# A causal rope attention ordered anew over one PSUM pool, with one more row group's front inside the routed feed-forward

## The chip, the core and the metric

One core of a Trainium2 chip runs the whole program. The core has five engines with queues of their own: PE (TensorE, matrix multiplies into PSUM), DVE (VectorE), ACT (ScalarE), POOL (GpSimd) and SP (SyncE, which here only issues DMAs). They order themselves by semaphores. PSUM has eight banks of 128 partitions by 512 float32 values. The metric is the device time of one execution in microseconds (us).

## The reference, cut to what matters

Two layers act on x, 2048 rows of 256. The first layer is

```python
h = layernorm(x) * (1 + ca) + sa
q, k, v = h @ wq.T, h @ wk.T, h @ wv.T          # 16 heads of 16, rope on q and k
attn = softmax(where(causal, -inf, q @ k.T / 4)) # 2048 x 2048 for each head
x = x + ga * ((attn @ v) @ wo.T)
h = layernorm(x) * (1 + cb) + sb
x = x + gb * routed_ffn(h)                       # base product plus 2 of 16 low-rank experts
```

The second layer (a decaying linear attention and a ternary feed-forward) follows and is not touched.

## The kernel before, in words

The stages are Python functions that follow each other, each in a block that ends with all engines meeting: `modulation`, `rope_front` (q, k, v), `rope_attention`, `routed_ffn`, `decay_layer`, `ternary_ffn`.

**Attention.** The 16 heads make 4 groups of 4, the 2048 rows 4 query groups `cq` of 512. A step is one head group with one query group: 16 steps, the last head group in the order cq 3, 2, 1, 0 (`STEPS`). Each step needs two passes over the scores. The first finds the row maxima: PE multiplies a tile of 128 queries by up to 512 keys for two heads at once in two halves of the array (`score_piece`, L981), adds the causal mask on diagonal pieces (L991), and DVE reduces each head's bank of the pair by itself (`reduce_piece`, L900, two instructions of up to 512 columns). There are 320 such pieces, 640 reductions. POOL splits the negated maxima, PE transposes them (L1000, `shift`), ACT copies them out (L946) and SP writes them by DMA as two further rows of the query stack. The second pass is by 160 blocks of 128 keys: PE makes transposed scores for two heads at a time (`scores`, L1015), ACT takes the exponential (L955), POOL cuts the diagonal (L879), and PE multiplies by the values into bank 7 (`values`, L1033, a block usually in two half-blocks; each is four heads, recorded as eight instructions). At the end of a step ACT copies the sums (L963), PE transposes them (L1043, `turn`) and DVE divides (L913, L915). `prob` holds four blocks.

**Banks.** Banks 0 to 3 (`PM`) go round among maxima (two), `shift` and `turn` (one each) and the fronts (two); banks 4 to 6 (`ST`) go round among the exponentials' scores. `take_bank` waits for the reader of the bank's last use.

**The order.** Every engine walks through one list, made at build time by `attention_order`: it takes at each point the entry with the highest urgency among those that can start within 0.15 us, by estimated costs (`Plan`). Where PE would be idle or thinly used, a maxima pair is multiplied again into the same banks (`again`, from `spare` and `lacking` with `WINDOW` and `DENSE`). These repeats change nothing but PE's activity.

**Fronts.** A front takes one query group from attention to the feed-forward: `lift` (8 transposes, L349), `take_lifted` (DVE, L358), `project` (16 matmuls with wo, L365), `add_rows` (DVE, L379 to L403: gate, add to x, statistics, a root by four Newton rounds, normalize), `turn` (8 transposes, L412) and `modulate` (DVE, L419). Three of the four (`FRONTS = 3`, for cq 3, 2 and 1) lie in the attention's list; the fourth (cq 0) is done at the beginning of `routed_ffn`.

**Routed feed-forward.** It walks over 16 row tiles i = 4n + t. For a tile PE turns the weighted expert inputs (`turn`, L1162), makes the next tile's base product (L1153) and expands (L1171); DVE weighs (L1308), takes the result (L1317) and adds it to x (L1323); ACT copies (L1222). Once for each of the four groups come `hidden` (PE L1131, ACT sigmoid L1210, DVE L1266), `logits` (PE L1142, L1143), `choose` (DVE, L1271 to L1288) and `weigh`. Ahead of time come the next layer's norms (`ahead.moments` L1399, `normalize` L1416, `turn_rows` L1426). POOL adds a bias to x for each group (L1250). The last front's `lift` and `project` stand ahead of the tiles, its `add_rows` just before tile 0, its `turn` and `modulate` at tile 1.

## Time and profile before

| what | us |
|---|---|
| median of 3 runs (1539.4 to 1554.39) | 1550.95 |
| the profiled execution | 1540.23 |
| its span, first to last instruction | 1538.2 |
| attention, first maxima pair to the end of its last front | 111.4 to 593.4 |
| routed feed-forward | 594 to 695 |

PE has a mean granted clock of 0.956 of full speed. In the profile a row of the windows view gives each engine's busy time in a stretch, with the number of its instructions in brackets, then the granted clock, the DMA share and GB/s. A row of the lines view ends in busy time and mean duration of one, then idle time before the group and what ended it. A row of the timeline is start, duration, engine, line, what is written from what, the count merged, and in brackets the idle time before it. PE's matmuls overlap, so its busy time is no measure of its load; the steps from start to start are.

### The profile page before, as it was taken

To read this page: it belongs to the slowest core of one execution; us is meant where nothing else is said; L and a number is where in the kernel's file an instruction comes from. 1 tells how busy PE (TensorE), PEld (TensorE's weight loads), DVE (VectorE), ACT (ScalarE), POOL (GpSimd) and SP (SyncE) were. 2 spreads that over 40 slices of the span, in tenths; PEclk is the share of its full clock that TensorE was granted. 3 is DMA by queue.
4 is the path that set the end of the run, shared out by engine and by line. 5 is a ranking of instruction groups with operands and counts; after the bars stand their busy time and mean duration, and the time that the engine had idled before them with its cause. 6 is when DMAs were issued, how large, how long until landed. Compare 5 with 4: busy or idle time off the path is not lost. (4 is left out here: it accounts for less than half of the span.)

```text
span 1538.2 us, 27794 instructions
## 1 busy us (share of the span) xinstructions
PE 1428.0 (93%) x10514; PEld 1065.6 (69%) x10514; DVE 976.0 (63%) x1917; ACT 751.0 (49%) x1444; POOL 426.6 (28%) x378
## 2 busy tenths in 40 slices
PE   3789999999999996888999999999999999998897
PEld 1456554444444443557999998988899898997686
DVE  5787888888998745763535454452666747457453
ACT  1122547778777771144454535354453434333463
POOL 3100000101000012012534426152452615344352
PEclk8896989999999997899999999999999999999899
DMA  4154100301100001002000101001010111102000
GB/s 172 55 172 134 32 2 2 84 3 33 53 2 2 3 1 58 1 1 90 8 32 14 49 14 50 4 18 42 29 62 20 34 39 35 52 1 82 29 28 28
DMA packets 32116, 60.39 MB, mean 39 GB/s; under 512 B 6259, under 2 KB 16244, under 8 KB 29940
## 3 DMA queue, kind: packets, MB, share of 16 engines
q1 hardware_dynamic: 31988, 58.64, 11.5%
q8 instruction: 85, 1.39, 0.4%
q14 instruction: 43, 0.35, 0.1%
HBM read 42.63 MB, written 15.73 MB: 38 GB/s over the span
## 5 line engine op out<-in xcount | busy, mean ns | idle before, releaser
L900 DVE TENSOR_REDUCE ra_pm<-psum 128x1 f32<-128x512 f32 (+3 forms) x640 | 347.3, 605 | 52.1 <-PE psum L991 30.0
L955 ACT ACTIVATE ra_prob<-psum 128x512 f32<-128x512 f32 (+3 forms) x640 | 304.1, 532 | 113.9 <-PE psum L1015 109.1
L981 PE MATMUL psum<-kst,qst 48*128 48x512 f32 (+3 forms) x894 | 168.3, 420 | 7.1 <-DVE ra_pm L900 6.2
L1033 PE MATMUL psum<-ra_prob,vg 128*32 128x256 f32 (+2 forms) x2176 | 173.3, 395 | 1.0 <-POOL ra_prob L879 0.5
L94 PE MATMUL psum<-h1h,ahead_wh 128*128 128x512 f32 x384 | 161.5, 421 | 4.8 <-PEq L70 4.8
L1015 PE MATMUL psum<-qst,kst 50*128 50x512 f32 (+3 forms) x640 | 156.8, 447 | 2.5 <-ACT ra_prob L955 2.1
L96 PE MATMUL psum<-h1h,ahead_wl 128*128 128x512 f32 x384 | 152.5, 397 | 0.0
L95 PE MATMUL psum<-h1l,ahead_wh 128*128 128x512 f32 x384 | 151.7, 395 | 0.0
L1015 PEld LDWEIGHTS psum<-qst,kst 50*128 50x128 f32 x640 | 73.0, 189 | 88.9 <-ACT ra_prob L955 77.2
L981 PEld LDWEIGHTS psum<-kst,qst 48*128 48x128 f32 x894 | 90.3, 206 | 58.5 <-DVE ra_pm L900 40.6
L2024 DVE TENSOR_TENSOR x<-x,psum 128x512 f32<-128x512 f32 x56 | 38.2, 686 | 140.3 <-PE psum L96 140.3
L1917 POOL TENSOR_TENSOR da_ssum<-da_ssum,fe_upd 128x512 f32<-128x512 f32 x64 | 85.5, 1336 | 125.8 <-ACT fe_upd L1670 125.8
L1920 POOL TENSOR_TENSOR da_ogl<-fe_xn,da_ogh 128x512 fp32r<-128x512 f32 x64 | 84.3, 1318 | 118.7 <-ACT da_ogh L1682 118.7
L1655 ACT ACTIVATE v_all<-psum 128x512 f32<-128x512 f32 x128 | 76.2, 598 | 79.2 <-PE psum L96 79.1
L879 POOL TENSOR_SCALAR_AFFINE_SELECT ra_prob<-ra_prob 128x512 f32<-128x512 f32 x64 | 40.8, 638 | 223.8 <-ACT ra_prob L955 223.7
L1655 ACT ACTIVATE ahead_h<-psum 128x512 f32<-128x512 f32 x64 | 38.2, 597 | 129.3 <-PE psum L96 129.3
L1789 PE MATMUL psum<-ahead_xn,attn 128*128 128x128 f32 x512 | 96.8, 276 | 2.7 <-DVE ahead_xn L1997 2.7
L2015 DVE TENSOR_TENSOR fe_xn<-fe_aT,ahead_h 128x512 f32<-128x512 f32 x64 | 60.5, 946 | 55.3 <-ACT fe_aT L1666 27.2
L1792 PE MATMUL psum<-da_qd,da_state 128*128 128x128 f32 x480 | 92.8, 275 | 0.0
L1655 ACT ACTIVATE attn<-psum 128x512 f32<-128x512 f32 x64 | 38.3, 598 | 106.1 <-PE psum L96 106.0
L1906 POOL TENSOR_TENSOR da_qd<-v_all,ahead_qdec 128x512 f32<-128x512 f32 x64 | 82.1, 1289 | 27.0 <-ACT v_all L1655 16.5
L1976 DVE TENSOR_SCALAR da_ktok<-psum,ahead_kbdec 128x512 f32<-128x512 f32 x64 | 47.9, 748 | 65.0 <-PE psum L1753 65.0
(243 smaller groups left out, 3115.7 us busy)
## 6 DMA issues: line engine op xcount, KB each, us to landing
qk_parts<-part SPq DMA_DIRECT2D x16, 512.0 KB, 4.4
ahead_raw<-in_wpair SPq DMA_DIRECT2D x8, 1024.0 KB, 5.4
kst<-qk_parts SPq DMA_DIRECT2D x96, 64.0 KB, 2.3
qst<-qk_parts SPq DMA_DIRECT2D x96, 64.0 KB, 2.3
mod_wm<-in_wmod SPq DMA_DIRECT2D x2, 1536.0 KB, 7.7
ternary<-da_tout SPq DMA_DIRECT2D x24, 128.0 KB, 1.9
fe_wo<-in_wo SPq DMA_DIRECT2D x9, 256.0 KB, 2.9
x<-in_x SPq DMA_DIRECT2D x1, 2048.0 KB, 13.6
```

Of the source, the lines that this page charges most:

```text
L94: nc.tensor.matmul(out, a[0], b[0], start=start, stop=False)
L95: nc.tensor.matmul(out, a[0], b[1], start=False, stop=False)
L96: return nc.tensor.matmul(out, a[1], b[0], start=False, stop=stop)
L900: nc.vector.tensor_reduce(pm[:, s % 2, t, 2 * pr + hh, p:p + 1], PM[(at + hh) % MB][:, 0:w], AX.X, ALU.max).then_inc(sem["red"], 1)
L955: nc.scalar.activation(prob[:, b % NB, h, off:GN], ST[e % SB][:, off:GN], ACT.Exp, scale=float(DK) ** -0.5).then_inc(sem["exp"], 1)
L981: last = nc.tensor.matmul(out[hh][:, 0:w], qst[on, gi % 2, pr, cq * GN + t * P:cq * GN + (t + 1) * P], kst[on, gi % 2, pr, p * GN:p * GN + ...
L1015: nc.tensor.matmul(ST[(e + hh) % SB][:, off:GN], kst[on, gi % 2, pr, kb * P:(kb + 1) * P], qst[on, gi % 2, pr, cq * GN + off:(cq + 1) * GN ...
L1033: last = nc.tensor.matmul(AV[h * VW:(h + 1) * VW, on], vg[:, gi % 2, kb, h, :], prob[:, b % NB, h, on], start=(kb == 0), stop=(kb == GT * ...
L1655: nc.scalar.activation(dst, src, f, scale=scale).then_inc(sem["evac"], 1)
L1789: last = nc.tensor.matmul(out, v[:, b, h * D1:(h + 1) * D1], smask[:, n % 2, t, :], start=True, stop=(b == 0))
L1792: last = nc.tensor.matmul(out, state[:, b, :], qd[:, b * P:(b + 1) * P], start=False, stop=True)
L1917: nc.gpsimd.tensor_tensor(ssum[:, cols(j)], ssum[:, cols(j)], sq[:, n % 2, :], ALU.add).then_inc(sem["ssum"], 1)
```

## The change

It replaces the planner, the way banks are given, the reduction of a maxima pair, and the place of the third front; in the feed-forward it moves `hidden`, `logits`, `choose`, `shares` and `sigmoid` of the later groups to later tiles. The core of the diff:

```diff
-MB, SB = 4, 3
+POOL = 7
-WINDOW, DENSE = 3.4, 0.8
-FRONTS = 3
+FRONTS = 2
+SWITCH, MASKS, SEEN, FREE, TURN, ROWS, CUT, LOAD = 0.09, 0.14, 0.3, 0.1, 0.45, 3.2, 1.0, 30.0
+SECOND_LOAD, PARTS = 70.0, 4.0
+WINDOW, DENSE = 3.4, 0.65
+BEAM = 250
+LIFT, PROJECT, NORM = 0.95, 3.6, 9.5
+pair = lambda w: 0.012 + 0.437e-3 * w
+reduce_pair = lambda w: 0.1 + 2.02e-3 * w
+exp_one = lambda w: 0.065 + 0.84e-3 * w
+values_of = lambda w: 0.03 + 1.68e-3 * w
...
+def doubles(s):
+    b = min((0, 2, 4), key=lambda i: max(s.free[i], s.free[i + 1], s.pe))
+    return b, b + 1
+def singles(s):
+    return sorted(range(POOL), key=lambda i: (max(s.free[i], s.pe), -s.free[i ^ 1] if i < POOL - 1 else -1e9))
...
+def promise(s):
...
+    return max(*ends, late) + 0.5 * sum(ends)
...
+def attention_order():
...
+        for s in beam:
+            for _, _, new in moves(s):
+                place = new[3:8] + new[8:12]
+                worth = promise(new)
+                if place not in best or worth < best[place][0]:
+                    best[place] = (worth, new)
+        beam = [new for _, new in sorted(best.values(), key=lambda x: x[0])[:BEAM]]
...
+def repeated(s, kinds):
...
+            length = pair(MAXIMA[s.m][1][3])
+            idle = step(new, kinds[i + 1])[1] - new.pe if i + 1 < len(kinds) else 0.0
+            spare = int(min(idle, s.dve - new.pe - SEEN) / length)
+            dense = sum(b - max(a, new.pe - WINDOW) for a, b in streams if b > new.pe - WINDOW)
+            lacking = round((DENSE * WINDOW - dense - length) / length) if at > WINDOW else 0
+            again = max(0, min(4, spare), min(2, lacking))
...
+        def take_banks(pe, n):
+            due = {}
+            for b in order[n][-1]:
+                if (n, b) in freed:
+                    reader, count = freed[n, b]
+                    due[reader] = max(count, due.get(reader, 0))
+            for reader, count in due.items():
+                pe.wait_ge(reader, count)
+            return [bank[b] for b in order[n][-1]]
...
-                    for hh in range(2):
-                        v.wait_ge(sem["pm"], 2 * n + hh + 1)
-                        nc.vector.tensor_reduce(pm[:, s % 2, t, 2 * pr + hh, p:p + 1], PM[(at + hh) % MB][:, 0:w], AX.X,
-                                                ALU.max).then_inc(sem["red"], 1)
+                    v.wait_ge(sem["pm"], 2 * n + 2)
+                    nc.vector.tensor_reduce(pm[:, s % 2, t, 2 * pr:2 * pr + 2, p],
+                                            bank.whole[:, banks[0]:banks[0] + 2, 0:w], AX.X,
+                                            ALU.max).then_inc(sem["red"], 1)
```

The new planner keeps up to 250 partial orders at each length, each with the estimated times of PE, DVE, ACT and every bank; maxima and fronts take an aligned pair of banks 0 to 5, an exponential any two of the seven, preferably neighbours. A half-block of values may now be followed by any entry, as before. `FRONT_STEP` names the steps whose `norm` the two fronts wait for.

In `routed_ffn` (PE's stream; DVE's and ACT's follow it):

```diff
-        FIRST = GROUPS - 1
+        FIRST, SECOND = FRONTS, FRONTS + 1
...
-                    if t == 0 and n + 1 < GROUPS:
+                    if t == 0 and 0 < n < GROUPS - 1:
+                        hidden(n + 1)
+                    if t == 1 and n + 1 < GROUPS:
                         logits(n + 1)
-                    if t == 2 and n + 2 < GROUPS:
-                        hidden(n + 2)
                     if i == 1:
                         feed.turn(pe, FIRST, ROWS)
+                    if i == 2:
+                        pe.wait_ge(feed.sem["mod"], KD * SECOND)
+                        feed.lift(pe, SECOND, ROWS)
+                    if i == 3:
+                        feed.project(pe, SECOND, ROWS)
+                    if i == 5:
+                        feed.turn(pe, SECOND, ROWS)
                     if t == 3 and 0 < n < GROUPS:
+                        if n == 1:
+                            pe.wait_ge(feed.sem["mod"], KD * GROUPS)
                         ahead.turn_rows(pe, n - 1, ROWS)
...
-                    if n == FIRST:
-                        gp.wait_ge(feed.sem["xn"], GROUPS)
+                    if n >= FIRST:
+                        gp.wait_ge(feed.sem["xn"], n + 1)
...
+                    if i == 2:
+                        feed.take_lifted(v, SECOND, ROWS)
+                    if i == 3:
+                        feed.add_rows(v, SECOND, ROWS)
+                    if i == 5:
+                        feed.modulate(v, SECOND, ROWS)
```

On DVE `choose(n + 1)` moves from t = 0 to t = 1 and `hidden` to t = 0 of the group before; on ACT `sigmoid(n + 1)` stands at t = 0 and `shares(n + 1)` at t = 2. The front that was the third of the attention (cq 1) is now FIRST, at the beginning; the one for cq 0 is SECOND.

## Rows read from the trace of the kernel before

**Rows 1.** Windows: us, PE, PEld, DVE, ACT, POOL busy (instructions), PEclk, DMA, GB/s

```profile
112.00:150.00 38.00, 34.65 (x251) 21.96 (x248) 28.71 (x59) 9.14 (x20) 3.39 (x8) 0.69 0.42 131
...
300.00:500.00 200.00, 198.35 (x2040) 90.70 (x2032) 179.35 (x337) 158.66 (x325) 19.07 (x39) 1.00 0.07 18
112.00:523.00 411.00, 401.48 (x3957) 198.32 (x3953) 356.35 (x681) 281.03 (x585) 41.19 (x84) 0.95 0.12 34
523.00:594.00 71.00, 58.99 (x484) 32.59 (x482) 36.99 (x113) 39.20 (x88) 8.25 (x14) 0.95 0.00 1
594.00:695.00 101.00, 85.23 (x298) 50.12 (x298) 64.21 (x208) 28.19 (x52) 18.25 (x10) 0.85 0.07 23
```

**Rows 2.** Waits, 112 to 523 us: line <- releaser: us in total, times, longest

```profile
PEld psum L1015 <- ACT ra_prob L955: 65.3, 162, 0.8
PEld psum L981 <- DVE ra_pm L900: 40.6, 97, 1.2
...
DVE ra_pm L900 <- PE psum L991: 30.0, 53, 2.8
```

**Rows 3.** Lines by shape, whole span; the last as the page merges them

```profile
L900 DVE TENSOR_REDUCE ra_pm<-psum 128x1 f32<-128x512 f32 x448 | 278.1, 684 | 24.1 <-PE psum L981 19.9 <-PE psum L991 2.8
...
L900 DVE TENSOR_REDUCE ra_pm<-psum 128x1 f32<-128x128 f32 x64 | 15.3, 285 | 12.6 <-PE psum L991 12.6
...
L981 PE MATMUL psum<-kst,qst 48*128 48x512 f32 (+3 forms) x894 | 168.3, 420 | 7.1 <-DVE ra_pm L900 6.2
```

**Rows 4.** Timeline of DVE, two reductions one behind the other

```profile
117.39 1.29 DVE L900 TENSOR_REDUCE ra_pm<-psum 128x1 f32<-128x512 f32 x2 [0.95 <-PE psum L991]
```

**Rows 5.** Timeline of PE in the middle and in the tail of the attention

```profile
352.42 0.50 PE L1015 MATMUL psum<-qst,kst 50*128 50x512 f32 x2
352.85 0.64 PE L1033 MATMUL psum<-ra_prob,vg 128*32 128x256 f32 x8
353.42 0.73 PE L981 MATMUL psum<-kst,qst 48*128 48x512 f32 x4
...
530.45 1.07 PE L1033 MATMUL psum<-ra_prob,vg 128*32 128x256 f32 x16
```

**Rows 6.** Timeline of the attention's end, PE and DVE

```profile
577.64 3.72 PE L365 MATMUL psum<-fe_wo,fe_aT 128*128 128x256 f32 x16
...
582.85 0.66 PE L1043 MATMUL psum<-ident,ra_sums 128*128 128x128 f32 x4 [0.70 <-ACT ra_sums L963]
...
589.86 0.42 DVE L915 TENSOR_TENSOR attn<-psum,ra_rec 128x256 f32<-128x256 f32 x1
591.86 1.53 DVE L419 TENSOR_SCALAR v_all<-psum,mods 128x512 f32<-128x512 f32 x2 [1.58 <-PE psum L412]
```

**Rows 7.** Timeline of the feed-forward, engines mixed

```profile
598.37 1.28 DVE L358 COPY fe_aT<-psum 128x512 f32<-128x512 f32 x2
...
617.24 1.27 DVE L379 TENSOR_TENSOR fe_upd<-psum,gates 128x512 f32<-128x512 f32 x2
...
621.43 0.39 PE L1142 MATMUL psum<-ff_rw,ff_r 64*128 64x16 f32 x2
...
624.69 1.38 DVE L403 TENSOR_SCALAR fe_xn<-x,fe_mv,fe_rstd 128x256 f32<-128x256 f32 x4
...
626.46 0.69 PE L1162 MATMUL psum<-ident,ff_wxa 128*128 128x128 f32 x2 [2.39 <-DVE ff_wxa L1308]
...
626.94 3.62 PE L1153 MATMUL psum<-ff_wbase,v_all 128*128 128x512 f32 x4
...
631.66 1.04 PE L412 MATMUL psum<-ident,fe_xn 128*128 128x128 f32 x8
...
632.76 1.88 PE L1153 MATMUL psum<-ff_wbase,v_all 128*128 128x512 f32 x4
...
635.43 1.93 PE L1131 MATMUL psum<-v_all,ff_rw 128*64 128x512 f32 x4
...
641.27 1.41 DVE L1399 BATCH_NORM_STATS2 ahead_stats<-x 128x6 f32<-128x256 f32 x4
```

More of the change, by code:

```diff
@@ L11 @@
+import collections
+import itertools
 from contextlib import ExitStack
@@ L747, in attention_order @@
[L747 to L757 removed]
+BLOCKS = [(s, kb) for s, (_, cq) in enumerate(STEPS) for kb in range(GT * (cq + 1))]
@@ new lines, with put @@
+EXP_ACT = rest([2 * exp_one(w) for w in WIDTHS for _ in range(2)])
+VALUES_PE = rest([sum(values_of(w) for w in halves(b)) + 2 * SWITCH for b in range(len(BLOCKS))])
+State = collections.namedtuple("State", "pe dve act kind half m e b shifted summed turned front free av ready part row "
+                                        "sums normed done front_at order")
+def put(free, *pairs):
+    free = list(free)
+    for bank, until in pairs:
+        free[bank] = until
+    return tuple(free)
+def doubles(s):
+    b = min((0, 2, 4), key=lambda i: max(s.free[i], s.free[i + 1], s.pe))
+    return b, b + 1
@@ new lines, in repeated @@
+def repeated(s, kinds):
+    streams = []
+    step = lambda s, kind, again=0: next(m for m in moves(s, again) if m[0] == kind)
+    for i, kind in enumerate(kinds):
+        _, at, new = step(s, kind)
+        if kind == "max":
+            length = pair(MAXIMA[s.m][1][3])
[4 more added lines that the diff above has]
+            again = max(0, min(4, spare), min(2, lacking))
+            _, at, new = step(s, kind, again)
+        streams = streams[-20:] + [(at, new.pe)]
+        s = new
+    out = []
+    link = s.order
+    while link:
+        link, entry = link
+        out.append(entry)
+    return out[::-1]
@@ L976, in score_piece @@
                                 pe.wait_ge(stacks.sem[f"c{j}"], CHUNK_LOADS)
-                    out = [take_bank(pe, at + hh) for hh in range(2)]
                     for n in range(again + 1):
```

378 lines of the change are left out of this document (166 added, 212 removed).

## The prediction

> **What bounds the kernel now.** I read the windows first. Attention takes 482 us (111.4 to 593.4) and has two parts: from 112 to 523 DVE still has maxima to find, from 523 on only exponentials, values and fronts are left. In the first part DVE is busy 356.35 of 411 us (87%), ACT 281.03 (68%); in the 71 us of the second DVE 36.99 and ACT 39.20 [rows 1]. The reader is to see that no engine is full over the whole: DVE has 393 us of work, ACT 320. In the calm stretch from 300 to 500 DVE reaches 179.35 of 200, 90%, at a granted clock of 1.00, which is the 2.4 GHz level [rows 1].
>
> PE's busy time says little since matmuls overlap, so I add up starts. A score pair of 512 columns costs 0.23 us (four instructions take 0.73, two 0.50), a half-block of values 0.43 (16 instructions 1.07, eight 0.64); a lone pair between other kinds holds PE 0.43, from 352.42 to 352.85, and a lone half-block 0.57, from 352.85 to 353.42 [rows 5]. 640 pairs of all widths make about 126 us, the values 117, masks 18, transposes 17, three fronts 17, changes of kind about 50 (272 half-blocks, nearly each alone, so some 500 changes by 0.1). Of the 894 maxima matmuls 254 are repeats [rows 3]: 127 pairs, 29 us. Together 374 of the 482 us; 108 are waiting.
>
> Then the waits: PE's weight loads wait 65.3 us for ACT to free an exponential's bank and 40.6 us for DVE to free a maxima bank, while DVE waits 30.0 us for PE's masks [rows 2]. Three engines, each with 320 to 393 us of work, hold each other up in one fixed order with split banks. That, not one full engine, is the 482 us. The feed-forward's 101 us belong to PE and DVE in turns [rows 1].
>
> **The change part by part.** *Paired maxima.* A reduction of 512 columns lasts 684 ns, one of 128 lasts 285 [rows 3]: 1.04 ns a column, 152 ns fixed. Two in a row take 1.29 us [rows 4], so the second starts 0.606 after the first and 0.078 of each lies under the next. One instruction of 1024 columns then lasts 0.285 + 896 x 0.00104 = 1.216 and holds DVE 1.138, where two hold it 1.212. That saves 0.074, and 320 x 0.074 = 24 us of DVE. The trace has no reduction over two banks. Bounds: 320 x 0.152 = 49 us if the whole fixed part goes, and a loss of 40 us if both banks coming free together doubles PE's 40.6 us of waiting; I take 24, by the row of two in a row. The reduction now also waits for the second head, but the two heads' matmuls run together, two in 0.50 [rows 5].
>
> The Trainium skill (VectorE: DVE Perf Modes, "The TRN2 errata") gives a DVE instruction that reads PSUM a fixed 120 cycles at 0.96 GHz beside one per element, 125 ns. By that the pairs would save 320 x 0.125 = 40 us instead of 24, an estimate from that page; the rows show half of the fixed part hidden by the next instruction, so the sum keeps 24.
>
> *Seven banks in one pool, a searched order.* This removes no work except repeats (PE 29 us, off the path wherever they only filled idle time) and some changes of kind. What it can do is raise DVE's share. DVE's work in the first part falls from 356 to 332. The first 38 us (28.71 busy, clock 0.69 [rows 1]) stay: the pipeline fills, and the next head group's keys are not there. The other 328 us of work took 373 us, 88%. Less 24 it is 304. How well the new order runs no row shows. Bounds: 88% as now (345 us) and 97% (313); I take 93%, a little above the 90% of the calm stretch, because most of PE's 106 us of bank waits fall on banks of one kind while the other kind may be free: 327 us. First part 38 + 327 = 365 us instead of 411.
>
> The new waits are PE's: an exponential pair now waits for both banks before its first head, not bank by bank. Behind it in PE's queue stand values and maxima that could run, and DVE and ACT wait for those. Its price is inside the 88 to 97%. SP's loads and POOL's cuts keep their places in the list and move only with it.
>
> *The third front leaves attention.* Its `project` takes 3.72 us of PE amid the last values; after the last `turn` at 582.85 the stage still waits for that front's DVE chain until 591.86 + 1.53, while the last division, 0.7 us of DVE right behind the `turn`, is held until 589.86 [rows 6]. Without it attention would end near 584.4: 9 us, and about 2 of the 3.72, so 11. The second part is 71 - 11 = 60; exponentials that keep pace with the maxima (ACT had 39.20 us of them left, at 68% before) can take more off. Bounds 0 and 24, I take 12: 48 us. Attention is then 365 + 48 = 413, and **69 us** shorter.
>
> *The front inside the tiles.* This costs. PE gets `lift` and `turn` at 1.04 each and `project` at 3.72 [rows 6, 7]: 5.8. `project` stands behind tile 3; DVE then holds `add_rows`. Of its length from 617.24 to 626.07 (8.8 us [rows 7]) about 8.4 come after `project`'s last half; `moments` (1.8 from 641.27 on) and the weighing (0.4) follow. PE has turn, base product, expansion and `hidden` to do meanwhile: 0.4 + 1.88 + 0.9 + 1.93 [rows 7]: 5.1. It stands still for 10.6 - 5.1 = 5.5 us. `logits` (2.5 us from 621.43) lay under the first front's `add_rows`, after which PE still waited 2.39 for the weighing [rows 7]; moved to tile 1 it is uncovered: 2.5. Sum 5.8 + 5.5 + 2.5 = **14 us**. The DVE steps `take_lifted` (1.28) and `modulate` (1.53) lie beside PE's base products. After such a standstill the base products run at half pace (3.62 against 1.88 [rows 7]), 3.5 us over two tiles if it happens again; if DVE's idle third takes more of it, the price is 8. Bounds 8 and 22.
>
> The waits for `mod` ahead of `lift` and `turn_rows` cost nothing: `modulate` is one or two tiles earlier on DVE. POOL's bias waits for the fronts' `xn`; behind it stand the next layer's signs and low parts, first wanted at tile 7, and the rows it adds to are wanted at tiles 8 and 12. The order of `sigmoid` and `shares` on ACT changes which tile pays for a table load, not the path. The weights, loads and later layers stay.
>
> **Sum.** -69 + 14 = -55 on the profiled execution's 1540.23 (2.0 of it around the span): 1485. That execution lies 10.7 below the median of the runs, 1550.95, which spread from 1539.4 to 1554.39; runs of the changed kernel may do the same, so I add 4 and say **1489**.
>
> **The rivals.** *The search does better* (the 97%, 313 + 38, and a second part of 36): attention 387, -95 + 14 gives 1459, with the spread 1463. For it: 106 us of bank waits to take. Against it: estimates meet a chip whose costs vary, and DVE, PE and ACT would all have to run near full.
>
> *Only the pairs and the tail pay* (88%: 345 + 38 + 60 = 443): -39 + 14 gives 1515, with the spread 1519. For it: a fixed order with estimated costs is what the kernel has already.
>
> *The feed-forward eats it*: 88% as above, no gain from the tail's 11 (the front was hidden under exponentials) and the full 22: -28 + 22 gives 1534, up to 1545 with the spread, no measurable change (about 1% is what a measurement of this kernel can tell). Against it: PE's 6 us of idling at the end are in the rows.
>
> *PE's clock falls, slower than before.* Between 112 and 150 the granted clock is 0.69, in the middle 1.00 with repeats in the list [rows 1, 3]. The new constants ask for fewer repeats and the order packs work differently. PE's own work without repeats, third front and some changes of kind is about 325 us at 2.4 GHz; of today's 108 us of waiting I leave 60. At mean clock c the stage takes 325/c + 60. It equals 482 - 14 at c = 0.80: below that the kernel is not faster. At 0.70 it is 524, 42 longer, and with 14 the kernel takes 1596. For it: the 0.69, and that the 1.00 was read with 254 repeats in the stream. Against it: when DVE moves faster PE has real work where repeats stood.
> The Trainium skill (TensorE: Matmul & The Clock Gate, "A second HAM failure mode: psum-queue depth-cycling") tells of a matmul stream that cycles through banks with small pauses and swings between the two clock levels although its median matmul is at the full one. The trace shows 1.00 over 200 us with such pauses, so this case speaks against it so far.
>
> **How the numbers follow.** Forecast 1489: 0.50. Better search 1463: 0.20. Pairs and tail alone 1519: 0.15. Eaten, 1534 to 1545: 0.08. Clock, above 1560: 0.07. The first three are faster by over 1% (below 1535): 0.85; same 0.08; slower 0.07. The range leaves out the clock, most of the eaten case and the far end of the better search: 1452 to 1532. The likeliest case alone, with 8 to 22 for the feed-forward and 91 to 95% for DVE: 1478 to 1501.
>
> **What would show it.** Right: 320 reductions of 1024 columns or less, near 1.2 us each; DVE over 90% busy from 150 us to the last maxima; last maxima near 477, attention's end near 525, the feed-forward 115 us long with a PE standstill of 4 to 8 us behind `project`; far fewer repeats; granted clock 0.9 or more. Wrong: a pair at 1.29 or more, waits for banks as long as before, PE's clock below 0.85 in the attention, or a feed-forward over 125 us.

## The result and the profile after

The changed kernel takes 1533.7 us (median of 20 runs, 1525.36 to 1547.84) beside 1549.18 (20 runs, 1536.61 to 1554.39) for the one before: ratio 0.9921, 95% interval 0.9893 to 0.9948. That is 0.8% less, within 1%. The forecast was 1489, its range 1452 to 1532. Ratios here and below are of runs at most 1.5% above the fastest of their kernel (one of twelve is left out with the joined reductions alone, three of six with the wider search), medians of all runs.

The profiled execution of the changed kernel took 1542.02 us (span 1540.3, mean granted clock 0.947), the one of before 1540.23 (clock 0.956). The one lies in the upper half of its spread, the other in the lower. Over the 20 runs of the changed kernel the time falls by 12.7 us for each 0.01 of mean clock (correlation -0.98). So a stage is to be read with its clock, which the windows view gives. The stages begin at the first reduction, at the end of the last reduction, at the start of the feed-forward and at PE's start on the next layer:

| profiled run | first part | tail | attention | feed-forward | after it |
|---|---|---|---|---|---|
| before | 411.6 | 71.0 | 482.6 | 101.0 | 842.7 |
| forecast | 365 | 48 | 413 | 115 | as before |
| after | 425.2 | 38.1 | 463.3 | 123.4 | 842.1 |

The forecast for a profiled execution was 1485, and this one took 57 more. The table splits the miss: 60 too long in the first part, 10 too short in the tail, 8 too long in the feed-forward. The windows view of the changed kernel, beside [rows 1]; columns as there:

```profile
112.00:150.00 38.00, 32.81 (x326) 19.82 (x322) 31.61 (x35) 11.98 (x26) 3.38 (x8) 0.90 0.47 147
150.00:200.00 50.00, 49.08 (x314) 23.97 (x314) 31.28 (x31) 22.23 (x46) 2.96 (x6) 0.56 0.09 25
300.00:500.00 200.00, 196.97 (x2082) 93.01 (x2080) 174.75 (x186) 156.53 (x325) 19.10 (x39) 0.99 0.07 19
112.00:537.00 425.00, 411.34 (x4098) 201.71 (x4093) 338.18 (x363) 292.16 (x619) 43.03 (x88) 0.92 0.11 33
537.00:575.00 38.00, 30.66 (x295) 17.80 (x294) 24.31 (x75) 21.37 (x54) 7.88 (x11) 0.96 0.01 2
575.00:698.00 123.00, 96.68 (x330) 58.09 (x328) 71.64 (x242) 29.83 (x53) 18.30 (x11) 0.82 0.06 18
```

Read the third column of busy times: DVE has 338.18 us to do before the last maximum, 18 less than before. The joined reductions were to save 24. But its share fell, from 87% to 80% over the whole part and from 90% to 87% in the calm stretch. And 150 to 200 us has a clock of 0.56: nearly all of it lies at the lower level, 1.2 GHz.

The lines view of the changed kernel, the reductions by shape and PE's maxima products as the page merges them:

```profile
L940 DVE TENSOR_REDUCE ra_pm<-psum 128x2 f32<-128x1024 f32 x224 | 265.9, 1222 | 64.0 <-PE psum L1019 44.8 <-PE psum L1029 17.4
...
L1019 PE MATMUL psum<-kst,qst 48*128 48x512 f32 (+3 forms) x882 | 165.1, 429 | 3.4 <-DVE ra_pm L940 1.9
```

A joined reduction of 1024 columns lasts 1222 ns; 1216 was worked out from [rows 3]. The saved time stands again at the row's end: DVE's idle time before the widest reductions was 24.1 us [rows 3] and is 64.0. The repeats hardly fell, 882 matmuls against 894. The waits view, 112 to 537 us, beside [rows 2]:

```profile
DVE ra_pm L940 <- PE psum L1019: 44.8, 60, 3.8
PEld psum L1049 <- ACT ra_prob L995: 41.5, 95, 1.7
DVE ra_pm L940 <- PE psum L1029: 36.7, 38, 15.5
PEld psum L1019 <- DVE ra_pm L940: 36.4, 86, 0.8
```

The pool did take a third of PE's wait for ACT away (65.3 to 41.5). What took its place is DVE waiting for PE. And the place where the clock falls, in PE's timeline:

```profile
140.51 0.43 PE L1067 MATMUL psum<-ra_prob,vg 128*32 128x128 f32 x8
143.55 0.79 PE L1049 MATMUL psum<-qst,kst 50*128 50x512 f32 x2 [2.61 <-DMA qst<-ra_srow]
144.11 1.51 PE L1019 MATMUL psum<-kst,qst 48*128 48x512 f32 x6
145.39 1.09 PE L1049 MATMUL psum<-qst,kst 50*128 50x512 f32 x4
```

PE waits 2.61 us for the DMA that brings the second step's shift rows. From 143 to 193 us the granted clock is 0.50.

### The profile page after: what moved, and what is told of

Same layout as the page of the kernel before. It is cut to its first block and busy times, and to the rows that moved or that the text cites. A ratio compares the mean times of both kernels' runs of the same rounds, so it can differ in the third digit from the quotient of the medians.

```text
span 1540.3 us, 27228 instructions
## 1 busy us (share of the span) xinstructions
PE 1420.1 (92%) x10502; PEld 1062.1 (69%) x10502; DVE 948.6 (62%) x1597; ACT 746.0 (48%) x1445; POOL 428.0 (28%) x378
## 5 line engine op out<-in xcount | busy, mean ns | idle before, releaser
L940 DVE TENSOR_REDUCE ra_pm<-psum 128x2 f32<-128x1024 f32 (+3 forms) x320 | 327.1, 1062 | 84.4 <-PE psum L1019 44.8
L995 ACT ACTIVATE ra_prob<-psum 128x512 f32<-128x512 f32 (+3 forms) x640 | 297.0, 546 | 121.1 <-PE psum L1049 116.7
L1019 PE MATMUL psum<-kst,qst 48*128 48x512 f32 (+3 forms) x882 | 165.1, 429 | 3.4 <-DVE ra_pm L940 1.9
L1049 PE MATMUL psum<-qst,kst 50*128 50x512 f32 (+3 forms) x640 | 135.3, 440 | 9.6 <-DMA qst<-ra_srow 6.0
L1019 PEld LDWEIGHTS psum<-kst,qst 48*128 48x128 f32 x882 | 84.0, 202 | 75.0 <-DVE ra_pm L940 36.4
L1049 PEld LDWEIGHTS psum<-qst,kst 50*128 50x128 f32 x640 | 62.7, 196 | 68.7 <-ACT ra_prob L995 43.9
L1067 PEld LDWEIGHTS psum<-ra_prob,vg 128*32 128x32 f32 x2176 | 49.3, 111 | 67.3 <-ACT ra_prob L995 29.6
L2061 DVE TENSOR_TENSOR fe_xn<-fe_aT,ahead_h 128x512 f32<-128x512 f32 x64 | 57.2, 893 | 56.8 <-ACT fe_aT L1712 27.6
```

What stands on the lines that cost most here:

```text
L940: nc.vector.tensor_reduce(pm[:, s % 2, t, 2 * pr:2 * pr + 2, p], bank.whole[:, banks[0]:banks[0] + 2, 0:w], AX.X, ALU.max).then_inc(sem["r ...
L995: nc.scalar.activation(prob[:, b % NB, h, off:GN], bank[entry[-1][h % 2]][:, off:GN], ACT.Exp, scale=float(DK) ** -0.5).then_inc(sem["exp" ...
L1019: last = nc.tensor.matmul(out[hh][:, 0:w], qst[on, gi % 2, pr, cq * GN + t * P:cq * GN + (t + 1) * P], kst[on, gi % 2, pr, p * GN:p * GN + ...
L1049: nc.tensor.matmul(out[hh][:, off:GN], kst[on, gi % 2, pr, kb * P:(kb + 1) * P], qst[on, gi % 2, pr, cq * GN + off:(cq + 1) * GN], start=T ...
L1067: last = nc.tensor.matmul(AV[h * VW:(h + 1) * VW, on], vg[:, gi % 2, kb, h, :], prob[:, b % NB, h, on], start=(kb == 0), stop=(kb == GT * ...
```

## The experiments

Eighteen runs, in the order in which they settle the terms. "First part" and "attention" are read from their profiles as in the table, one execution each.

**One part of the change at a time.** Joined reductions in the order of before, for the 218 of 320 pieces whose two banks are neighbours:

```diff
+                    if joined[n]:
+                        v.wait_ge(sem["pm"], 2 * n + 2)
+                        nc.vector.tensor_reduce(pm[:, s % 2, t, 2 * pr:2 * pr + 2, p],
+                                                bank.whole[:, at % MB:at % MB + 2, 0:w], AX.X,
+                                                ALU.max).then_inc(sem["red"], 1)
```

> The kernel before with its own order and bank rounds; only the reductions of a maxima pair are joined where the two banks are neighbours (218 of 320 pairs; the others fall on the last and the first bank of the round). If DVE sets the pace of the maxima (the prediction's step), 218 x 0.074 = 16 us less than before. If PE's stream in its fixed order sets it, DVE's saving comes back as DVE waiting: 0 to 5 us less, and DVE's idle time before the reductions grows by what its busy time loses.

Measured 1564.4 us, 1.0099 (1.0063 to 1.0136): 1% slower, which neither theory had. DVE's work before the last maximum is 347.18 us, 9 less, and the part is 15 longer. Both kernels reduce the same 320 pieces in the same order, so they can be compared piece by piece. Windows of this run, the second from the end of the 101st piece to that of the last:

```profile
175.00:222.00 47.00, 45.56 (x264) 20.68 (x268) 27.17 (x39) 19.89 (x37) 0.42 (x2) 0.53 0.00 1
258.80:539.10 280.30, 275.43 (x2859) 127.36 (x2858) 240.52 (x315) 218.82 (x458) 31.60 (x62) 1.00 0.09 25
```

and of the kernel before:

```profile
175.00:222.00 47.00, 44.82 (x412) 23.82 (x412) 38.91 (x74) 24.95 (x51) 2.96 (x6) 0.89 0.01 2
244.90:523.50 278.60, 275.68 (x2861) 127.97 (x2860) 247.72 (x469) 218.81 (x458) 31.47 (x62) 1.00 0.09 25
```

From 175 to 222 us the clock is 0.53 against 0.89 and DVE gets 11.7 us less done; just ahead of it PE's weight loads stood idle up to 1.2 us at a time, and PE waited for joined reductions. Up to the 41st piece this run is 1 us behind, at the 101st 14, at the last 15.7. At the full clock the same 219 pieces take 280.3 us against 278.6, with 7 us less work for DVE. So joining by itself neither pays nor costs there; the 15 us are lost where the clock is at half. The same order, now with two reductions as before, but the first bank given back only with the second (lines against the joined run):

```diff
-                        nc.vector.tensor_reduce(pm[:, s % 2, t, 2 * pr:2 * pr + 2, p], ...
+                        nc.vector.tensor_reduce(pm[:, s % 2, t, 2 * pr, p:p + 1], PM[at % MB][:, 0:w], AX.X, ALU.max)
+                        v.wait_ge(sem["pm"], 2 * n + 2)
+                        nc.vector.tensor_reduce(pm[:, s % 2, t, 2 * pr + 1, p:p + 1], PM[(at + 1) % MB][:, 0:w], AX.X,
+                                                ALU.max).then_inc(sem["red"], 1)
```

> The kernel before with two reductions each as before, but in the 218 of 320 pieces whose two banks are neighbours the first bank is given back only with the second. It is the run with joined reductions alone without their saving. If the later return of the first bank is what turned that run's saving into a loss, this one loses the saving on top: 1575 to 1595 (1564.4 plus 218 times 74 ns, 16 us, give or take the clock). If the later return costs nothing and the joined run was slow for another reason, it stays at 1545 to 1556.

Measured 1573.5 us, 1.0165 (1.011 to 1.0221), at a mean clock of 0.933 in the profiled run; the median lies just under the first theory's range. Its last 219 pieces:

```profile
271.70:553.40 281.70, 276.16 (x2861) 128.05 (x2860) 248.07 (x469) 218.85 (x458) 31.47 (x62) 1.00 0.09 25
```

With what it does to the clock, the later return of the first bank costs 26 us by the medians, and joining saves 9 of them. At the full clock it costs 3 us over 219 pieces, and joining saves 1.4 of those. The rest is lost before, where the clock is at half from 148 to 159 and from 182 to 261 us. An attempt to hold the clock of the joined run by two more repeats of each score product between a step's `shift` and its first exponentials:

```diff
+                    if entry[0] == "shift":
+                        between = 2
...
-                        score_piece(*entry[1:], at)
+                        score_piece(*entry[1:3], entry[3] + between, at)
```

> The order of before with joined reductions (1564.4 us), with two more repeats of every score product between the transposition of a step's maxima and that step's first exponentials, where the tensor engine waited 0.8 to 1.2 us at a time for a joined reduction and the granted clock fell to half from 177 to 222 us. Theory one: joining alone came out slower because these longer waits let the clock fall. Then the clock of 175 to 220 us is 0.85 or more, and the time 1540 to 1553. Theory two: the waits themselves cost it; then the clock rises or not, and the time stays at 1558 or more.

Measured 1596.85 us, 1.0321 (1.027 to 1.0372). The clock held to 210 us, and the 81st piece ended at 213.6 us, 4.6 earlier than in the kernel before; then it lay at half to some 254. The row of PE's maxima products:

```profile
L992 PE MATMUL psum<-kst,qst 48*128 48x512 f32 (+3 forms) x1434 | 218.7, 393 | 10.4 <-DVE ra_pm L906 9.0 <-DVE ra_pm L911 0.7
```

That is 540 more than the 894 of [rows 3], 270 pairs of at most 0.23 us [rows 5], up to 62 us of PE; attention is 38 longer than in the joined run. The last 199 pieces, at the full clock, take 287.6 us against 253.8 before. So repeats beyond what fits into PE's waits are paid for, and this run can't settle between the two theories by its time: that it is far above 1558 is the repeats' doing.

Then the new feed-forward with the planner of before, two fronts (`FRONTS = 2`):

> The kernel before with its old planner and single reductions, but two fronts in the attention and the new feed-forward. By the profile after, the feed-forward grows by 22 us (101 to 123). If the third front cost the attention only its 9 to 11 us at the end, the kernel is 11 to 13 us slower than before; if the front also held up exponentials all along the tail, attention loses 20 or more and the two cancel (within 3 us).

Measured 1554.26 us, 1.0041 (1.0005 to 1.0077). The feed-forward is 123.3 us, as after; the tail falls from 71.0 to 66.8. But it has a clock of 0.84, against 0.95 before. The three runs above keep the third front and the order of before, and with a clock of 0.83 to 0.84 their tails are 76.0 to 77.8. So at a like clock the third front is worth 9 to 11 us, the first theory's 9 to 11. The time came out between the theories, 5 us above the kernel before by the medians. Next the new planner, pool and joined reductions with three fronts and the feed-forward of before (`FRONTS = 3`):

> The new planner, pool and pairs with three fronts in the attention and the old feed-forward. If the searched order and the pool are worth what the change shows plus what the feed-forward gives back (15 and 22 minus the front's 11), it is 25 us faster than before. If the new order is no better than the old one and the change lives from the third front alone, it is within 6 us of before.

Measured 1513.33 us, 0.9774 (0.9741 to 0.9806): faster than both kernels, and by 36 us, more than the first theory's 25. The first part is 389.8 us, attention 452.9, and the clock of the first part 1.00 from 200 us on. And the changed kernel without repeats (`again = 0`):

> The changed kernel with every repeat of a maxima pair left out (121 pairs, 28 us of PE by 0.23 each); the order is the same and the results are too. If PE's load sets the pace, it is 10 to 25 us faster than the changed kernel (1509 to 1524). If the repeats only fill waits, it is within 4 us. If they hold PE's clock up, it is slower than the changed kernel and the granted clock in the attention falls below that of the changed kernel (0.82 from 150 to 300 us, 0.99 from 300 to 500).

Measured 1532.33 us, 0.9906 (0.9874 to 0.9939), as with them. The clock falls all the same, behind a wait of 3.81 us at the same place, here for 17 us. The mean clock of its six runs is 0.945, that of the changed kernel's twenty 0.953; by their 12.7 us for 0.01 those would be some 10 us longer at 0.945. So repeats seem to hold the clock a little, and what they give back and what they cost to be about the same.

**The clock.** Score products before the wait for the rows, in banks taken anyway (`FILL` names the pairs for each step):

```diff
                     if kb == 0 and pr == 0:
+                        for _ in range(FILL.get(s, 0)):
+                            for hh in range(2):
+                                on = slice(hh * 64, hh * 64 + TERMS)
+                                nc.tensor.matmul(out[hh][:], kst[on, gi % 2, pr, kb * P:(kb + 1) * P],
+                                                 qst[on, gi % 2, pr, cq * GN:(cq + 1) * GN], start=True, stop=True)
                         pe.wait_ge(sem[f"rows{s % 2}"], 64 * (s // 2 + 1))
```

> The changed kernel with score products added, in the banks that the first exponentials of steps 0, 1, 3 and 10 take anyway and before the wait for the shift rows (2, 10, 5 and 5 pairs, overwritten afterwards), so that the tensor engine works through the four waits for the row transfers (0.57, 2.61, 1.45 and 1.33 us in the profile). Theory one: the long stretch at half clock from 143 to 193 us is set off by the 2.61 us wait and costs 12 to 20 us of attention by itself. Then the granted clock of 150 to 200 us rises from 0.56 to 0.9 or more, attention falls from 463 to 443 to 451 us, and the time to 1514 to 1522. Theory two: the order found for two fronts is longer by itself and the half clock only fills slack. Then attention stays within 4 us of 463 and the time within 1530 to 1537.

Measured 1522.01 us, 0.9833 (0.9786 to 0.988): 11.7 less than the change by the medians. Attention is 447.5 us, 15.8 less, all of it in the first part (409.0). The six runs have a mean clock of 0.962 and take 1523.0 on average; by its own 12.7 us for 0.01 the changed kernel would take 1523.4 at that clock. So what the filled waits give is the clock. The same 50 us of the changed kernel

```profile
143.00:193.00 50.00, 48.67 (x284) 23.90 (x284) 29.21 (x29) 20.10 (x42) 2.96 (x6) 0.50 0.16 46
```

and of this run:

```profile
143.00:193.00 50.00, 46.90 (x454) 23.32 (x450) 43.83 (x44) 33.95 (x68) 2.97 (x6) 1.00 0.16 46
```

PE is busy in both, with 284 matmuls in the one and 454 in the other. In the changed kernel's profile one wait of 2.6 us was followed by 50 us at half clock, with PE busy in 48.67 of them. The Trainium skill (TensorE: Matmul & The Clock Gate, "HAM oscillation — how this bites in real kernels") prices time at half clock at half of itself, by its rule an estimate of 25 us here. By the 61st piece, behind that stretch, this run was 17 us ahead, less than that, and 20.5 by the 106th; some 4.5 of them went again from 381 to 391 us, at half clock behind a row wait of 1.75 us that was left.

That the wait set the long stretch off is not shown. The run with the router's steps put back (below) has the same code in the attention, and there a like wait was followed by 7 us at half clock, while 41 us came later, behind waits of PE of at most 0.53 us in the 8 us ahead:

```profile
147.55 0.50 PE L1049 MATMUL psum<-qst,kst 50*128 50x512 f32 x2 [3.13 <-DMA qst<-ra_srow]
```

```profile
147.00:155.00 8.00, 7.24 (x40) 3.94 (x42) 3.58 (x3) 4.04 (x8) 0.00 (x0) 0.57 0.49 146
155.00:179.00 24.00, 22.11 (x234) 11.56 (x232) 23.07 (x25) 13.73 (x31) 2.97 (x6) 1.00 0.15 47
179.00:220.00 41.00, 40.74 (x222) 16.18 (x222) 24.41 (x24) 19.06 (x37) 1.27 (x2) 0.50 0.00 0
```

The same on the plan with three fronts:

> The new plan with three fronts and the feed-forward of before, with the same added score products before the row waits of steps 0, 1 and 3 (2, 10 and 3 pairs; waits of 0.58, 2.55 and 0.94 us). Its clock fell for some 10 us only behind the 2.55 us wait. Theory one (a wait of the tensor engine sets the clock off, and the clock is what is lost): 2 to 5 us less than the 1513.3 of the plan without them, 1508 to 1512. Theory two (the order alone decides): 1512 to 1516.

Measured 1509.24 us, 0.9741 (0.9709 to 0.9773): 4.1 less by the medians, as its 10 us of half clock let expect. The two intervals overlap, so alone this shows little.

**The order.** The order found for three fronts, the third one's entries taken out, and the changed feed-forward:

```diff
-    return list(repeated(first, kinds[::-1]))
+    return [e for e in repeated(first, kinds[::-1]) if e[0] not in FRONT or e[1] < FRONTS - 1]
```

> The changed kernel with the order that the new planner finds for three fronts, the third front's entries taken out of it, and the changed feed-forward with two fronts. It says whether the order or the place of the front is at fault. In the plan with three fronts the last norm ended 434.7 us after the first reduction and the third front took 18.2 us behind it; in the changed kernel the same norm ended after 462.1 us. If the order (with the clock that it holds) makes the difference, attention is 435 to 438 us here, the feed-forward 123, and the time 1516 to 1520: 14 to 18 below the change, and 3 to 7 above the plan with three fronts. If instead taking the third front out of attention brings the loss, attention is 455 to 465 us and the time 1530 to 1537.

Measured 1515.42 us, 0.9796 (0.9762 to 0.983), attention 435.7 and first part 389.7. Against the run with filled waits, at the same clock over the part (0.98), 19 us of the first part belong to the order itself. Keeping 1000 orders in place of 250 (`BEAM = 1000`), for two fronts:

> The changed kernel with 1000 orders kept at each step of the search in place of 250. Attention with the filled row waits was 447.5 us in its profile, while the order of the plan for three fronts gave 435.7. If the 12 us between them are the luck of a narrow search, the wider one gives attention of 438 to 455 us against 463.3, and 1510 to 1526. If two fronts make a longer order in any search, or the search's own costs stand too far from the chip, attention stays at 458 or more and the time at 1528 or more.

Its six runs go from 1501.03 us (mean clock 0.967) to 1530.31 (0.945), the median 1521.69; 0.9739 (0.968 to 0.9798). The profiled run, 1530.31, has half clock from 130 to 175 and from 185 to 212 us, and its attention is still 449.1. The first of these falls came with no wait of PE over 0.8 us in the 8 us ahead of it. So the width of the search was worth 14 us of attention even at a low clock, and long waits are not the only thing that the clock falls behind.

**What bounds the first part.** On the filled plan with three fronts, where the clock holds, each engine's work was cut in turn. The maxima over half of their columns (half of the scores are left out of the maxima):

```diff
-                                            bank.whole[:, banks[0]:banks[0] + 2, 0:w], AX.X,
+                                            bank.whole[:, banks[0]:banks[0] + 2, 0:w // 2], AX.X,
```

> The filled plan with three fronts, each maximum taken over the first half of its columns only (the row maxima leave out half of the scores). Its 320 reductions take 329 us there; with the times of the half as wide forms (688 ns for 512 columns, 422 for 256) they take some 195, 134 less. The stretch from the first to the last reduction is 388.5 us. If the vector engine is what bounds this stretch, as the forecast had it, it falls by 60 us or more. If the written order ties the three engines together and none of them bounds it alone, it falls by 10 to 40 us.

Its window from the first to the last reduction, with the plan's own ahead of it:

```profile
112.00:500.00 388.00, 379.08 (x4006) 186.28 (x4004) 336.37 (x363) 282.00 (x594) 41.40 (x84) 0.99 0.12 36
```

```profile
112.00:494.60 382.60, 374.43 (x4006) 183.36 (x4002) 204.98 (x363) 281.82 (x593) 41.12 (x84) 0.99 0.13 36
```

131 us less work for DVE, 6 us less time, 1504.27 in all (0.9724, 0.9671 to 0.9777): less than either theory had. An engine that was 87% busy could lose two fifths of its work to almost no effect. The exponentials over half their columns (all but the first eight blocks):

```diff
+                            end = GN if b < 2 * NB else off + (GN - off) // 2
```

> The filled plan with three fronts, each exponential of all but the first eight blocks taken over the first half of its columns (half of the probabilities are left as an earlier block had them). The 640 exponentials take 300 us there, and with the times of the half as wide forms (399 ns for 256 columns against 604 for 512) some 200. If the scalar engine bounds the stretch of 388.5 us from the first to the last reduction, it falls by 50 us or more; if no engine bounds it alone, by 5 to 30 us; if the scalar engine has slack everywhere, by less than 5.

ACT 187.70 us in place of 282.00, the part 383.0, 1501.68 in all (0.9712, 0.9658 to 0.9766). The products with the values over half their columns (half of each sum of all but the first block of a step is left out):

```diff
+                    if kb:
+                        on = slice(on.start, on.start + (on.stop - on.start) // 2)
```

> The filled plan with three fronts, each product of probabilities and values of all but the first block of a step over the first half of its columns (half of each sum is left out). These products hold the tensor engine for some 168 us of the stretch, so 70 to 80 less. The engine's busy share there is 97 to 99%. If the tensor engine bounds the stretch of 388.5 us, it falls by 50 us or more; if no engine bounds it alone, by 5 to 30 us; the granted clock may fall with the smaller work, which would take some of it back.

The part 384.4 at a clock of 0.95, 1502.92 in all (0.9715, 0.9656 to 0.9773). Each alone gives 4 to 6 us of the part: in a fixed order the others hold the place. Then the maxima halved once more, and the planner told so (`reduce_pair` with half its slope, the filled waits chosen anew):

> Again the maxima over half of their columns, and this time the planner is told so (its cost of a reduction is halved in the columns), so that the order is found anew for a vector engine with 130 us less to do. With the order kept, the stretch from the first to the last reduction fell only from 388.5 to 382.6 us. If the vector engine is a bound that only the old order hid, the stretch now falls to 350 us or less and the time by 30 or more from 1509. If the tensor engine's own stream sets the length, it stays at 370 or more and the time at 1495 or more.

```profile
112.00:470.00 358.00, 353.24 (x3887) 176.75 (x3883) 194.15 (x357) 278.81 (x600) 41.33 (x84) 1.00 0.13 39
```

1477.81 us (0.956, 0.9509 to 0.961), the part 359.1. Ordered anew, 142 us less of DVE are worth 29; the part lies between the two theories' bounds, the time meets the first. DVE is then busy in 54% of it. What holds the part at 359 is not shown: PE is busy in 353.24 of 358 us, but its weight loads still wait 43.9 us there for ACT and 28.9 for DVE. The new order also has 76 repeated pairs fewer (724 matmuls against 876). The two reductions of a pair taken apart again in the filled plan, in the same order:

```diff
-                    nc.vector.tensor_reduce(pm[:, s % 2, t, 2 * pr:2 * pr + 2, p], ...
+                    nc.vector.tensor_reduce(pm[:, s % 2, t, 2 * pr:2 * pr + 1, p],
+                                            bank.whole[:, banks[0]:banks[0] + 1, 0:w], AX.X, ALU.max)
+                    nc.vector.tensor_reduce(pm[:, s % 2, t, 2 * pr + 1:2 * pr + 2, p], ...
```

> The filled plan with three fronts (1509.2 us), each joined reduction taken as two reductions again, in the same order and banks. It gives the vector engine some 24 us more (320 times 74 ns). If the vector engine bounds the stretch of 388.5 us from the first to the last reduction, it grows by 18 to 26 us; if no engine bounds it alone, by 3 to 12, and the time to 1512 to 1522.

```profile
112.00:516.00 404.00, 393.89 (x3994) 190.86 (x3990) 353.70 (x681) 282.26 (x594) 41.22 (x84) 0.95 0.12 34
```

1525.58 us (0.985, 0.9796 to 0.9905). DVE has 17.3 us more (54 ns a pair, not 74) and the part 16.7; but the clock was at half from 142 to 180 here. From the end of the 61st piece to the last, first this run and then the plan with joined reductions:

```profile
196.70:516.40 319.70, 313.87 (x3342) 148.22 (x3334) 288.42 (x555) 248.29 (x523) 34.88 (x70) 1.00 0.08 22
184.70:500.40 315.70, 311.48 (x3342) 147.43 (x3334) 275.07 (x296) 248.18 (x522) 35.03 (x70) 1.00 0.08 22
```

At the full clock 13.4 us more of DVE cost 4.0: that is the theory in which no engine bounds the part alone. The other 12.7 were lost by the 61st piece, where the clock was low.

**The feed-forward.** The router's steps back at the tiles of before, the second front left where the change put it (PE's lines; DVE's and ACT's likewise):

```diff
-                    if t == 0 and 0 < n < GROUPS - 1:
-                        hidden(n + 1)
-                    if t == 1 and n + 1 < GROUPS:
+                    if t == 0 and n + 1 < GROUPS:
                         logits(n + 1)
+                    if t == 2 and n + 2 < GROUPS:
+                        hidden(n + 2)
```

> The changed kernel with the router's work (hidden, logits, choose, shares, sigmoid) back at the row tiles it had before; only the second front stays between the tiles. The changed feed-forward took 123.4 us in its profile against 100.9 before: 22.5 more, where 14 was forecast. Theory one: 6 to 10 of the 22.5 come from the moved router work, which no longer lies in the tensor engine's waits for the two fronts (standstill behind add_rows 6.67 us against 2.39 before, logits uncovered at the second tile). Then the feed-forward falls to 113 to 117 us and the time to 1524 to 1528 from 1533.7. Theory two: the second front alone makes all of it, by its chain and the half clock behind it; then 121 to 125 us and 1531 to 1536.

The feed-forward is 113.4 us in place of 123.4, as the first theory had it; the time 1529.38 (0.9855, 0.9815 to 0.9896), 4.3 less by the medians and 10 by the ratios. PE's timeline of the changed kernel at the places that differ

```profile
604.89 0.69 PE L1193 MATMUL psum<-ident,ff_wxa 128*128 128x128 f32 x2 [6.67 <-DVE ff_wxa L1348]
605.37 3.62 PE L1184 MATMUL psum<-ff_wbase,v_all 128*128 128x512 f32 x4
...
610.43 0.39 PE L1173 MATMUL psum<-ff_rw,ff_r 64*128 64x16 f32 x2
...
636.11 0.69 PE L1193 MATMUL psum<-ident,ff_wxa 128*128 128x128 f32 x2 [5.73 <-DVE ff_wxa L1348]
...
664.97 2.07 PE L1202 MATMUL psum<-ff_wexp,ff_wxaT 128*128 128x256 f32 x4 [3.70 <-ACT ff_wxaT L1262]
666.97 0.61 PE L1173 MATMUL psum<-ff_rw,ff_r 64*128 64x16 f32 x2
```

and of this run:

```profile
601.16 0.39 PE L1173 MATMUL psum<-ff_rw,ff_r 64*128 64x16 f32 x2
...
607.89 0.69 PE L1193 MATMUL psum<-ident,ff_wxa 128*128 128x128 f32 x2 [4.10 <-DVE ff_wxa L1348]
...
636.28 0.69 PE L1193 MATMUL psum<-ident,ff_wxa 128*128 128x128 f32 x2 [5.03 <-DVE ff_wxa L1348]
...
654.17 0.39 PE L1173 MATMUL psum<-ff_rw,ff_r 64*128 64x16 f32 x2
...
660.37 1.03 PE L1202 MATMUL psum<-ff_wexp,ff_wxaT 128*128 128x256 f32 x4
```

At its old tile `logits` is what PE does while DVE is in `add_rows` (601.16, ahead of the standstill), and at tile 8 it is what PE does while ACT prepares the next layer's tables: the next expansion, at 660.37, has no wait, where the changed kernel waits 3.70 us at 664.97. Moved one tile on, the same instructions come after those waits, once at half clock (0.61 against 0.39). The run puts `hidden`, `choose`, `shares` and `sigmoid` back too, so the share of `logits` alone is read from the timeline and not measured.

**Taken together.** The order for three fronts with the third taken out, the router's old tiles and the filled waits:

> The order found for three fronts with the third taken out, the feed-forward with only the second front between its tiles and the router's work where it was before, and the added score products before the row waits of steps 0, 1 and 3. If the three causes found so far (order, moved router work, clock behind the row waits) add up, attention is 433 to 437 us, the feed-forward 112 to 115, and the time 1500 to 1506. If the second front between the tiles costs what it saves whatever the rest does, it stays within 4 us of the filled plan with three fronts, 1505 to 1513.

Measured 1498.89 us, 0.97 (0.966 to 0.974): attention 434.4, feed-forward 114.5. The causes add up. Against the filled plan with three fronts the third front's move now seems to pay: 10.4 us by the medians, but 0.4% by the ratios, whose intervals overlap. With the wider search for two fronts in place of that order:

> The changed kernel with the wider search (1000 orders kept), the router's work back at its old row tiles, and added score products before the row waits of steps 0 and 2 (3 and 7 pairs; 0.58 and 1.54 us in the profile of the wider search). If the causes add up and the granted clock holds, 1487 to 1497 us, below the 1498.9 of the three taken together with the narrow search. The wider search's own runs lay at 1501 to 1505 where the mean granted clock was 0.964 or more and at 1527 to 1530 at 0.944; if the clock there falls for another reason than the row waits, runs of both kinds are seen again, up to 1518.

Measured 1495.07 us, 0.9654 (0.9613 to 0.9696), mean clocks 0.963 to 0.971: the lowest time with the whole work, 3.5% below the kernel before and 2.5% below the change; its interval and that of the run before it overlap.

## Why the forecast was wrong

**The step that failed is DVE's share.** "I take 93%" set the first part at 365 us by DVE alone. Measured are 425.2, and no profiled run with the whole work came below 383.5 (the last one above); there DVE is busy 335.76 of 383.5 us, 88%, where 365 asked for 91 and the kernel before had 87. The first section had read it rightly (no engine is full, three hold each other up), and the sum then went on as if DVE were the bound. PE's own work, 374 us by the first section's addition and some 368 without the third front (29 of them repeats, which hardly fell), was not set against the 413 forecast for the attention: it asked 89% of PE beside 91% of DVE. The halved maxima show that DVE was no bound: its work is worth next to nothing in a given order, and 29 us for 142 in a new one. What the floor is there stays open. Of the 60 us too many, the profiles give 16 to the clock (425.2 to 409.0 with the waits filled), 19 to this order against the one for three fronts (409.0 to 389.7), and 25 to a share that no run reached; the wider search won back 6 of these.

**The clock.** This was a rival at 0.07, with "below 0.85" in the attention as its sign. The sign didn't come (0.92 over the first part), but 150 to 200 us had 0.56. The rival's mechanism was fewer repeats. That is not it: the repeats hardly fell, and without them the time is the same. What the forecast did not price is a wait of PE with nothing else ordered to run, as for the row DMA of the second step. Six runs with such waits filled have a higher clock, 0.962 against 0.953, and the gain is the clock's. What sets a single long stretch off stays open: the same attention code had one of 50 us behind a wait of 2.61 us and in another execution one of 41 us behind waits of at most 0.53. The rule of the Trainium skill on small pauses (TensorE: Matmul & The Clock Gate, "A second HAM failure mode: psum-queue depth-cycling") had been put aside by the calm stretch. That still stands at 0.99 with its pauses, but the falls of the joined run and of the wider search, behind pauses of at most 1.2 and 0.8 us, are of the kind that it tells of.

**The joined reductions.** Their length was right within 6 ns. Their worth, 24 us of DVE, was 17 (54 ns a pair). The 40 us worked out from the 120 cycles of the Trainium skill (VectorE: DVE Perf Modes, "The TRN2 errata") are further off still. In the order of before they lost 15 us. The bound for that, "a loss of 40 us if both banks coming free together doubles PE's 40.6 us of waiting", had another mechanism: PE's weight loads waited 35.9 us for maxima banks there, not 81, and the loss lies where the clock was at half.

**The third front and the tail.** Forecast 48 us, measured 38.1. Part of this is only moved: the longer the first part, the more exponentials are done in it. Where the first part was short, with the order for three fronts or the wider search, the tail is 45.9 to 46.1, close to the 48. The front itself was put at 11 us: at a like clock its removal gave 9 to 11 in the order of before, and 17.2 between the plan with three fronts and its order with two, where the clock of the tail also rose from 0.93 to 1.00.

**The feed-forward.** 14 was forecast and 22.4 measured, just outside the bounds. The standstill behind `project`, 5.5, was right (5.73). So was the front alone, 11.3 forecast (5.8 + 5.5) and 12.4 measured with the router's steps left in place. The term that failed is `logits`, put at 2.5 for one uncovered place. Three such places came behind the waits that they had filled (610.43, 641.40 and 666.97 us; 2.6, 2.6 and 4.3 long), and moving the router's steps cost 10 us as a whole. "The order of `sigmoid` and `shares` on ACT changes which tile pays for a table load, not the path" was wrong about what travelled with them.

The measured 1533.7 lies by the number at the rival that the feed-forward eats it (1534 to 1545). Of its mechanism the 22 us of the feed-forward came true; but the tail did gain, and the first part, which it had 28 us shorter, became 14 longer.

## What to carry to other kernels

Where several engines are each 70 to 90% busy in one written order, as here, cutting the busiest one's work buys almost nothing until the order is found anew; set every engine's total against the forecast length before taking the highest share for the bound. When a step is moved, ask first what it was covering at its old place. And price a tensor engine's wait not only by its length: fill those that can be foreseen, for in one profile the time at half clock behind one was twenty times as long.

## What the runs showed of the hardware

- After a 2.61 us wait the granted clock stayed at 0.50 for 50 us with PE busy in 48.67 of them. In the plan with three fronts a wait of 2.55 us at the same step was followed by some 10 us only. The same attention code as in the first case had in another execution 7 us behind a wait of 3.13, and 41 us behind none over 0.53. What decides no run here shows.
- One DVE reduction over two PSUM banks, 1024 columns, takes 1222 ns. Averaged over the pairs of all widths it saves 54 ns against two reductions one behind the other.
- The spread from run to run goes with the clock: 12.7 us for each 0.01 of mean granted clock in the changed kernel, 1501 to 1530 us for one and the same kernel with the wider search. Where the clock is full, the same pieces in the same order take nearly the same time (278.6, 280.3 and 281.7 us with three kinds of reduction).
